# Reordering the second phase's work on all five engines of a two-phase state-space kernel

### What does this kernel compute?

```python
x = L0_attn_u                                   # (2, 4096, 512)
xn = _layernorm(x)
s = ssm(xn, W_in, conv_w, ..., W_out)           # the second phase of the kernel
g = _silu(ffn(xn, W_r, W_k, W_v, mu_r, mu_k))   # the first phase
return x + s * g

def ssm(u, ...):                                # 16 heads of 64, state of 128
    z, xBC, dt = split(u @ W_in)                # 1024, 1280, 16 columns
    xBC = _silu(conv4(xBC) + conv_b)            # causal, 4 taps, per channel
    x, B, C = split(xBC)                        # 1024, 128, 128
    y = ssd(x * dt, A * dt, B, C) + x * D       # diagonal part + state part, chunk by chunk
    y = y * _silu(z)
    y = y * rsqrt(mean(y * y) + EPS) * norm_w
    return y @ W_out
```

### What does the change do?

No instruction is added, removed or resized in the loop; each engine gets another order. On TensorE, `diag(n, 1)`, `off(n, 0)` and `off(n, 1)` stand in one row, and so do `diag(n, 2)`, `off(n, 2)`, `diag(n, 3)` and `off(n, 3)`; `new_state(n, 3)` goes behind them, the first two transposes (`x_pair`) and the sum of squares go forward. On the DMA queue, `store_out` and the column load go in front of the tile load, and `load_grow(n, 2)` in front of `load_cum(n + 1, 1)` and `load_grow(n, 3)`. GpSimd gates y after both grown copies of C, ScalarE starts the next tile's decay before the last `conv_tanh` and rounds the next x before `z_tanh(n, 2)`, and VectorE leaves `z_gate(n, 3)` and `add_y(n, 5)` on to the next tile's body. One wait is added, for the first tile alone.

```diff
@@ -1040,23 +1040,23 @@
                 load_cum(0, i, True)
 
             def body(n, first_tile, last_tile):
+                if not first_tile:
+                    store_out(n - 1)
                 if not last_tile:
+                    load_columns(n + 1)
                     load_x(n + 1)
-                    load_columns(n + 1)
                     load_cum(n + 1, 0)
-                load_grow(n, 3)
                 load_grow(n, 2)
                 if not last_tile:
                     load_cum(n + 1, 1)
-                if not first_tile:
-                    store_out(n - 1)
+                load_grow(n, 3)
+                load_rest(n, first_tile)
                 if not last_tile:
                     load_grow(n + 1, 1)
                     load_cum(n + 1, 3)
+                    load_dec(n + 1)
                     load_cum(n + 1, 2)
                     load_grow(n + 1, 0)
-                    load_dec(n + 1)
-                load_rest(n, first_tile)
 
             steps(sp_, body)
             for c in range(C):
@@ -1087,6 +1087,8 @@
                     if not first_tile:
                         pool.wait_ge(S["off_done"], 8 * n)
                         pool.wait_ge(S["state_set"], 4 * n)
+                    else:
+                        pool.wait_ge(S["w_lo_set"], KD)
                 elif i == 2:
                     pool.wait_ge(S["off_done"], 8 * n + 4)
                     pool.wait_ge(S["decayed"], 4 * n + 2)
@@ -1134,25 +1136,24 @@
                 if not first_tile:
                     gate_y(n - 1, 2)
                     sum_half(n - 1, 0)
-                grow_ct(n, 0)
-                if not first_tile:
                     gate_y(n - 1, 3)
+                decay_state(n, 0, first_tile)
+                if not first_tile:
                     sum_half(n - 1, 1)
                     sum_all(n - 1)
+                    rms_factor(n - 1)
+                grow_ct(n, 0)
                 grow_ct(n, 1)
                 if not first_tile:
-                    rms_factor(n - 1)
                     add_residual(n - 1, 0)
-                decay_state(n, 0, first_tile)
-                if not first_tile:
                     add_residual(n - 1, 1)
                 decay_state(n, 1, first_tile)
-                gate_y(n, 0)
                 decay_state(n, 2, first_tile)
                 grow_ct(n, 2)
                 grow_ct(n, 3)
+                gate_y(n, 0)
+                gate_y(n, 1)
                 decay_state(n, 3, first_tile)
-                gate_y(n, 1)
 
             steps(pool, body)
             gate_y(N - 1, 2)
@@ -1249,54 +1250,53 @@
 
             def body(n, first_tile, last_tile):
                 conv_in(n, 0, first_tile)
+                if not first_tile:
+                    squares(n - 1, 0)
                 conv_in(n, 1, first_tile)
+                if not first_tile:
+                    squares(n - 1, 1)
                 conv_tanh(n, 0, first_tile)
+                conv_tanh(n, 1, first_tile)
                 if not first_tile:
                     y_high(n - 1, 2)
-                    squares(n - 1, 0)
-                conv_tanh(n, 1, first_tile)
-                if not first_tile:
-                    squares(n - 1, 1)
                 conv_in(n, 2, first_tile)
+                decay(n, 4)
                 if not first_tile:
                     squares(n - 1, 2)
+                    squares(n - 1, 3)
                 conv_in(n, 3, first_tile)
-                decay(n, 4)
                 conv_tanh(n, 2, first_tile)
+                z_tanh(n, 0, first_tile)
                 conv_in(n, 4, first_tile)
                 conv_tanh(n, 3, first_tile)
                 if not first_tile:
-                    squares(n - 1, 3)
-                z_tanh(n, 0, first_tile)
+                    y_high(n - 1, 3)
+                conv_in(n, 5, first_tile)
+                decay(n, 5)
+                if not first_tile:
+                    read_ssq(n - 1)
                 conv_tanh(n, 4, first_tile)
+                conv_tanh(n, 5, first_tile)
+                conv_in(n, 6, first_tile)
                 b_copy(n, first_tile)
-                conv_in(n, 5, first_tile)
-                if not first_tile:
-                    y_high(n - 1, 3)
-                conv_in(n, 6, first_tile)
-                conv_tanh(n, 5, first_tile)
-                decay(n, 5)
-                if not first_tile:
-                    read_ssq(n - 1)
-                decay(n, 6)
                 conv_in(n, 7, first_tile)
                 conv_tanh(n, 6, first_tile)
-                conv_in(n, 8, first_tile)
+                decay(n, 6)
                 conv_tanh(n, 7, first_tile)
                 decay(n, 7)
+                conv_in(n, 8, first_tile)
+                z_tanh(n, 1, first_tile)
                 conv_in(n, 9, first_tile)
                 conv_tanh(n, 8, first_tile)
-                z_tanh(n, 1, first_tile)
+                if not last_tile:
+                    decay(n + 1, 0)
                 conv_tanh(n, 9, first_tile)
                 if not last_tile:
-                    decay(n + 1, 0)
                     decay(n + 1, 1)
+                    decay(n + 1, 2)
+                    round_x(n + 1)
                 z_tanh(n, 2, first_tile)
-                if not last_tile:
-                    decay(n + 1, 2)
                 y_high(n, 0, first_tile)
-                if not last_tile:
-                    round_x(n + 1)
                 z_tanh(n, 3, first_tile)
                 if not last_tile:
                     decay(n + 1, 3)
@@ -1316,9 +1316,9 @@
             for u in range(4):
                 decay(0, u)
             steps(act, body)
-            y_high(N - 1, 2)
             squares(N - 1, 0)
             squares(N - 1, 1)
+            y_high(N - 1, 2)
             squares(N - 1, 2)
             squares(N - 1, 3)
             y_high(N - 1, 3)
@@ -1431,10 +1431,11 @@
 
             def body(n, first_tile, last_tile):
                 if not first_tile:
-                    add_y(n - 1, 4)
-                    add_state(n - 1, 3)
+                    add_y(n - 1, 5)
+                    add_y(n - 1, 6)
+                    z_gate(n - 1, 3)
                     y_low(n - 1, 0)
-                    add_y(n - 1, 5)
+                    y_low(n - 1, 1)
                 conv_tap(n, 0, 0)
                 conv_tap(n, 0, 1)
                 conv_tap(n, 0, 2)
@@ -1442,73 +1443,71 @@
                 conv_tap(n, 1, 1)
                 conv_tap(n, 1, 2)
                 if not first_tile:
-                    add_y(n - 1, 6)
+                    add_state(n - 1, 3)
                 conv_out(n, 0, first_tile)
                 conv_out(n, 1, first_tile)
+                if not first_tile:
+                    add_y(n - 1, 7)
                 conv_tap(n, 2, 0)
                 conv_tap(n, 2, 1)
                 conv_tap(n, 2, 2)
-                if not first_tile:
-                    y_low(n - 1, 1)
                 conv_tap(n, 3, 0)
+                conv_tap(n, 3, 1)
                 conv_out(n, 2, first_tile)
-                conv_tap(n, 3, 1)
-                if not first_tile:
-                    add_y(n - 1, 7)
                 conv_tap(n, 3, 2)
                 conv_tap(n, 4, 0)
+                conv_out(n, 3, first_tile)
                 conv_tap(n, 4, 1)
                 conv_tap(n, 4, 2)
                 if not first_tile:
                     y_low(n - 1, 2)
-                conv_out(n, 3, first_tile)
+                conv_tap(n, 5, 0)
+                if not first_tile:
+                    y_low(n - 1, 3)
+                conv_tap(n, 5, 1)
+                conv_tap(n, 5, 2)
                 conv_out(n, 4, first_tile)
-                conv_tap(n, 5, 0)
-                conv_tap(n, 5, 1)
+                conv_out(n, 5, first_tile)
+                by_head(n, 0, first_tile)
+                conv_tap(n, 6, 0)
                 mask_g(n, first_tile)
-                conv_tap(n, 5, 2)
-                if not first_tile:
-                    y_low(n - 1, 3)
-                conv_tap(n, 6, 0)
                 conv_tap(n, 6, 1)
-                conv_out(n, 5, first_tile)
                 z_gate(n, 0)
                 conv_tap(n, 6, 2)
-                by_head(n, 0, first_tile)
+                conv_tap(n, 7, 0)
+                conv_tap(n, 7, 1)
+                if not first_tile:
+                    finish(n - 1, 0)
                 mask(n, 0)
-                conv_tap(n, 7, 0)
+                if not first_tile:
+                    finish(n - 1, 1)
+                conv_tap(n, 7, 2)
                 by_head(n, 1, first_tile)
-                conv_tap(n, 7, 1)
+                mask(n, 1)
                 conv_out(n, 6, first_tile)
-                if not first_tile:
-                    finish(n - 1, 0)
-                conv_tap(n, 7, 2)
+                mask(n, 2)
+                add_state(n, 0)
                 conv_tap(n, 8, 0)
-                if not first_tile:
```

(130 more changed lines are left out.)

### What does the profiler show before the change?

The page is one execution under the profiler, slowest core; times in us unless marked ns, Lnnn a source line. Parts: engine busy times, 40 slices in busy tenths (PEclk is TensorE's granted clock), DMA queues, the critical chain, the costliest instruction groups (busy, mean ns, idle before and its releaser), DMA issues.

```text
span 2452.8 us, 51160 instructions
## 1 busy us (share of the span) xinstructions
PE 2344.2 (96%) x16720; PEld 1984.1 (81%) x16720; DVE 1935.9 (79%) x3357; ACT 1432.5 (58%) x3243; POOL 1154.2 (47%) x932
## 2 busy tenths in 40 slices
PE   4999999999959999999999999999999999999998
PEld 3777777777748888888888888888888888888886
DVE  4787878787857888788888878888878888887876
ACT  3556565656556656566656566665656666665663
POOL 2333333333304555555545555555555555555555
PEclk8999999999979999999999999999999999999999
DMA  6233332232243334445333434433343533344341
GB/s 188 102 108 106 108 106 108 106 109 106 104 147 105 113 113 133 135 134 160 113 113 121 139 121 155 139 113 113 125 143 124 160 123 113 116 130 135 139 138 53
DMA packets 158588, 301.48 MB, mean 123 GB/s; under 512 B 26464, under 2 KB 65376, under 8 KB 158048
## 3 DMA queue, kind: packets, MB, share of 16 engines
q1 hardware_dynamic: 158560, 301.13, 37.6%
HBM read 230.80 MB, written 70.29 MB: 123 GB/s over the span
## 4 chain that ended last, share of the span: by engine, by line
PE 53%; issue 10%; POOL 6%; DVE 1%; ACT 1%; DMA 1%; POOLq 0%; SPq 0%; ACTq 0%; DVEq 0%
PE s_proj L1542 19%; PE s_out L1542 14%; PE s_state_ps L1542 4%; PE s_g_ps L1542 4%; PE s_state_ps L1610 3%; POOL s_ct_grown L1080 3%; PE s_pair L1640 3%; PE s_out L1640 1%; PE s_out L1625 1%; POOL ahead_w_in_raw L1096 1%; POOL s_state L1096 1%; PE s_pair L1598 1%; PE s_pair L1625 1%; PE s_g_ps L1584 1%; DMA ahead_w_in_raw<-cum_rows 1%
## 5 line engine op out<-in xcount | busy, mean ns | idle before, releaser
L1542 PE MATMUL s_proj<-s_x_hi,s_w_hi 128*128 128x260 f32 (+1 forms) x1792 | 532.5, 297 | 32.2 <-DVE s_w_lo L1379 20.6
L1542 PE MATMUL s_proj<-s_x_lo,s_w_hi 128*128 128x260 f32 (+1 forms) x1792 | 507.2, 283 | 0.0
L1542 PE MATMUL s_proj<-s_x_hi,s_w_lo 128*128 128x260 f32 (+1 forms) x1792 | 504.8, 282 | 0.0
L1343 DVE SCALAR_TENSOR_TENSOR ahead_w_in_raw<-s_proj,ahead_taps,ahead_w_in_raw 128x256 f32<-128x256 f32 x960 | 452.2, 479 | 44.5 <-ACT ahead_w_in_raw L1186 26.5
L1210 ACT ACTIVATE ahead_w_in_raw<-ahead_w_in_raw,s_cum 128x128 f32<-128x128 f32 x1024 | 325.2, 389 | 175.6 <-DMA ahead_w_in_raw<-cum_rows 175.1
L1080 POOL TENSOR_TENSOR s_ct_grown<-s_ct_grown,s_ct 128x1024 f32<-128x1024 f32 x128 | 304.4, 2389 | 170.7 <-DMA s_ct_grown<-grow_rows 142.1
L1542 PEld LDWEIGHTS s_proj<-s_x_hi,s_w_hi 128*128 128x128 f32 x1792 | 339.0, 189 | 54.9 <-DVE s_w_lo L1379 21.1
L1542 PEld LDWEIGHTS s_proj<-s_x_lo,s_w_hi 128*128 128x128 f32 x1792 | 339.5, 189 | 10.4 <-issue 7.7
L1542 PEld LDWEIGHTS s_proj<-s_x_hi,s_w_lo 128*128 128x128 f32 x1792 | 339.6, 190 | 0.0
L1186 ACT ACTIVATE ahead_w_in_raw<-s_proj,ahead_tap_bias,ahead_taps 128x256 f32<-128x256 f32 x320 | 178.8, 559 | 255.9 <-DVE s_xs L1354 134.9
L1104 POOL TENSOR_TENSOR s_gz<-s_xs,s_gz 128x512 f32<-128x512 f32 x128 | 169.2, 1322 | 210.7 <-DVE s_xs L1408 210.7
(11 more groups left out here) (192 smaller groups left out, 5785.2 us busy)
## 6 DMA issues: line engine op xcount, KB each, us to landing
s_ct_grown<-grow_rows SPq DMA_DIRECT2D x128, 512.0 KB, 5.9
ahead_w_in_raw<-cum_rows SPq DMA_DIRECT2D x128, 512.0 KB, 6.3
s_xh<-xh_cols SPq DMA_DIRECT2D x32, 520.0 KB, 8.8
s_xl<-xl_cols SPq DMA_DIRECT2D x32, 520.0 KB, 9.7
f_u<-in_L_attn_u SPq DMA_DIRECT2D x16, 1024.0 KB, 5.3
xh_cols<-f_xs_hi SPq DMA_DIRECT2D x16, 1024.0 KB, 4.6
xl_cols<-f_xs_lo SPq DMA_DIRECT2D x16, 1024.0 KB, 7.1
s_gate<-gate_rows SPq DMA_DIRECT2D x32, 512.0 KB, 7.6
```

Of the source, the lines that this page charges most:

```text
L1343: nc.vector.scalar_tensor_tensor(acc[:, q % 2, :], proj_ps[q % 2][:, t + 1:t + 1 + T], taps[:, j, t:t + 1], acc[:, q % 2, :], ALU.mult, AL ...
L1542: last = nc.tensor.matmul(out, a(k), b(k), start=(k == 0 and j == 0), stop=(k == blocks - 1 and j == 2))
```

### How fast was the old version?

| what | value |
| --- | --- |
| time, median of 3 runs | 2454.94 us (2454.0 to 2458.89) |
| the profiled execution's own time, and its span | 2454.51 us, 2452.8 us |
| TensorE (PE) busy | 2344.2 us, 96% of the span |
| VectorE (DVE) busy | 1935.9 us, 79% |
| ScalarE (ACT) busy | 1432.5 us, 58% |
| GpSimd (POOL) busy | 1154.2 us, 47% |
| mean granted TensorE clock | 0.989 of full speed |
| start of `diag(n, 0)` in two tiles that follow each other | 1503.93 and 1557.23 us: 53.3 us a tile |

### What happened to the run time?

Faster: a run takes 2.6% less time than it did.

The changed kernel takes 2393.98 us (2392.83 to 2397.55) where the kernel before took 2456.91 us on the same chip: 0.974 of the time, 95% interval 0.973 to 0.976, or 63 us less. The forecast was 2414 us in a range of 2390 to 2450. The mean granted TensorE clock is 0.987 of full speed in the profiled execution, against 0.989 before, so the clock has no part in the gain.

The account below looks back on a forecast made before the run. TensorE was taken to bound the second phase. Removing the wait (34 us) and half-width change-overs (23 us) wins 57 us, and 16 us comes back: 2455 - 57 + 16 = 2414 us, range 2390 to 2450 us.

Parts of the forecast that it names:

- The wait: On TensorE, off(n, 2) waits 1.05 us a tile for the grown copy of C; this should go, 34 us over 32 tiles.
- GpSimd's gating of y: On GpSimd, gating y no longer comes ahead of the grown copy for off(n, 2); part of the 34 us wait gain.
- The change-overs: On TensorE, half-width stretches cost about 0.24 us each; six become three, so 0.7 us a tile goes, 23 us.
- What comes back: Slack in the new order is short in several places; 0.5 us a tile, 16 us, allowed as loss.
- The two places that the forecast named as short of slack: Second transposes against conv_out(n, 5), and project(n + 1, 1) against z_gate(n, 3); within the 16 us allowance.
- The way to a slower kernel: Late decay row delays conv_tanh(n, 9); 2.65 us reaching TensorE through conv_out(n, 9) would give 2484 us; slower overall: chance 0.18.

### Why was the prediction right, and which sizes were off?

**What decided it.** TensorE is busy from end to end in the second phase, and it had two losses there: an idle wait of about 1.05 us a tile for the grown copy of C (C times a row of factors; GpSimd makes it when the row has been loaded), and the change-overs between full-width products and products in column halves, about 0.94 us a tile. The change removes this wait and halves the number of half-width stretches from six to three, and a tile falls from 53.31 to 51.32 us in the mean. Over 32 tiles these 2.0 us are 64 us, of which the first tile gives 5.4 us back; the two profiled executions differ by 57 us, the medians by 63 us. The cause was isolated from the other side: the kernel before with nothing but TensorE's new order of the units and three loads put in another order took 2387.4 us, ratio 0.973 to the kernel before on its chip, against 0.974 for the whole change. The new orders of ScalarE, VectorE and GpSimd add nothing to that that could be measured.

**The wait.** The forecast said that TensorE's wait for the third unit's grown copy is the landing of its load, which stood second and behind a later unit's product, and that it is worth 34 us. With that one load moved ahead of the other one in the kernel before, 31 us went and TensorE's waits vanished. The mechanism and nearly the size hold. The forecast had also named GpSimd's gating of y as a part of it; the order of GpSimd was not touched in this run, so that part was not needed.

**The change-overs.** The forecast priced a half-width stretch at 0.24 us and so the three that go at 0.7 us a tile. This term was too small. It compared a piece that stands alone, 1.03 us, with one followed by a single other piece, 0.93 us, and the second still carries a part of the cost: in the middle of the long stretches of the changed kernel such a piece takes 0.87 us. And it took the loss of the full-width neighbour from four transposes (0.14 us), where a state product right behind half-width work takes 1.05 us instead of 0.86, which is 0.19 us. Two kernels in which TensorE waits for nothing show the price of the three together: with the one load moved alone a tile took 52.2 us, with TensorE's new order and the three loads 51.2 us, so 1.0 us, or about 0.35 us for each. With two stretches put back into the changed kernel it took 2425.6 us; a tile grew by 0.94 us, of which 0.68 us, 0.34 us for each stretch, are change-overs and the rest is a new wait of the projection. The 1.99 us a tile of the whole change less 1.05 us for the wait leave 0.94 us, or 0.31 us for each of the three. The Trainium skill, page "TensorEngine Tiling (Array Packing)", section "Key Properties", says "Mode switching requires drain": changing the tiling mode, not just the tile, empties the engine. The trace agrees in that each change costs time, 0.31 to 0.35 us a stretch; that the engine is emptied it does not show by itself.

**What comes back.** The forecast allowed 0.5 us a tile, 16 us, for new waits. Almost none came in the steady tiles: from 1000 to 2340 us, 26 tiles, TensorE waited 0.8 us. The two places that the forecast named as short of slack gave no wait. So most of the 20 us between 2414 and 2394 is this allowance, and about 7 us more came from the change-overs than forecast. Both sizes were off the same way, and the time lies only 4 us above the lower end of the range.

**The way to a slower kernel.** The forecast named a path with 2484 us at its end: the tile load now stands just ahead of the next tile's first decay row, ScalarE waits for that row ahead of the last `conv_tanh`, and so the last `conv_out` and TensorE come late. The path is real, and its size was small. In the steady tiles ScalarE waits 1.38 us for this row where it had no wait before, and TensorE's last transposes just escape it, with 3 waits of 0.8 us together in 26 tiles. In the first tile the row landed 7.4 us after its issue and TensorE waited 3.83 us; that tile took 5.4 us more than the others. Later rows gained: ScalarE's wait for the one ahead of its rounding of x fell from 5.29 to 0.32 us.

The new DMA order can also cost the whole gain. With it and TensorE's new order of the units, and the rest in the order of before, the kernel took 2457.7 us, no faster than before. There the store's issue waits for GpSimd's residual, which ends 1.6 us after the tile's first half-width product begins; in the changed kernel the store is out 2.4 us ahead of that product. So the rest of the reordering makes this queue order nearly harmless. Which part of it does so (ScalarE's, VectorE's or GpSimd's order, or TensorE's other moves) was not tried.

**Why parts do not add up.** TensorE's order alone gained 15.5 us, the one load alone 31 us, and the two together only 24 us. A faster TensorE met the next late piece: with its order alone both grown copies (30.3 us of waits), with the load moved too the rounded x (23.5 us), held by a decay row that landed 8.7 us after its issue as the third of three loads. With that row put second, the three edits together gained 67 us.

### What carries over to other kernels?

On a bound engine, count the change-overs between array shapes and price them from a piece deep inside a long run of its own shape; pieces with only one like neighbour hide part of the cost. Before moving work on the bound engine, list what each later piece waits for and how much slack it has, since every microsecond won can make the next late load the limit: here TensorE's new order gave its full gain only with three loads in the right order (67 us), and with another queue order it gained nothing. A store at the head of an in-order DMA queue delays every load behind it by its own wait; here that wait ended 1.6 us too late. And look at the first tile by itself: a wait of 3.83 us stood there that the steady tiles hardly show.

### What was not expected of the hardware?

The landing time of a broadcast row of 512 KB depends much on what is issued just ahead of it, and not on its place in a burst alone. Two kernels that differ only in the order of three such loads show it, in one tile of each. In the order grown row, grown row, decay row, the second grown row landed 8.1 us and the decay row 8.7 us after its issue, and all three were there 10.2 us after the first issue. In the order grown row, decay row, grown row, the decay row took 5.8 us and the grown row, now third, 6.5 us, and all were there after 7.7 us. Why two grown rows in a row are slower stays open.

The medians of the tile load differ by its neighbours too; before and after, from the two pages (KB each, us to landing):

```profile
s_xh<-xh_cols SPq DMA_DIRECT2D x32, 520.0 KB, 8.8
```

```profile
s_xh<-xh_cols SPq DMA_DIRECT2D x32, 520.0 KB, 4.1
```

The same load of 520 KB lands in half the time when it does not follow the rows, gate and residual of the tile. With the new queue order and the other engines as before it took 4.3 us, so this goes with the queue order.
